# Last shared product from high and low parts, layer 0 moved ahead, and a new order of VectorE's work

## The edit

The shared product of the last quarter takes three float32r passes: rT is kept as r_hi and r_lo, down_w as dn_hi and dn_lo, in the memory of xin, h, rT and dn. ScalarE writes the high parts, VectorE subtracts for the low ones, through four strips of the tiles sel and bd. Layer 0 is taken apart: for quarters 2 and 3 the transposed product with the logits goes before the loop or into quarter 0, the product of rows between the up blocks of quarters 0 and 1. ScalarE writes the Sinkhorn matrix a second time, transposed (kepT), and the column step reads that. The order of VectorE's units, adds and mixings changes, the first group's low rows go from GpSimd to VectorE, and all loops over quarters are written out.

```diff
-ABSORB = 8
+ABSORB = (8, 6, 8, 8)
...
+        with ExitStack() as shared_space:
+            xin = shared_space.enter_context(nc.sbuf_tensor("xin", [P, QT, D], F32))
+            rT = shared_space.enter_context(nc.sbuf_tensor("rT", [P, IC, GT * P], F32))
+            dn = shared_space.enter_context(nc.sbuf_tensor("dn", [P, IC, D], F32))
+            h = shared_space.enter_context(nc.sbuf_tensor("h", [P, 2, QT, D], F32))
+        dnr = [None, None]
+        rr = [None, None]
+        dnr[0] = sb("dn_hi", [P, IC, D], F32R)
+        rr[0] = sb("r_hi", [P, IC, GT * P], F32R)
+        rr[1] = sb("r_lo", [P, IC, GT * P], F32R)
+        dnr[1] = sb("dn_lo", [P, IC, D], F32R)
+        h_rest = sb("h_rest", [P, QT, D])
         x1 = sb("x1", [P, QT, D])
-        h = sb("h", [P, 2, QT, D])
         xpre = sb("xpre", [P, QT, P])
...
+        raw_a, raw_b = (a[:, :, :].rearrange("p a b -> p (a b)") for a in (sel, bd))
+        raw = [a[:, n * 512:n * 512 + 512] for a in (raw_a, raw_b) for n in range(2)]
...
+        lgr2 = flat(sel[:, :, :])[:, 0:QT * NH].rearrange("p (t n) -> p t n", t=QT)
+        lgrs = (lgr[:, :, :], lgr[:, :, :], lgr2, lgr[:, :, :])
...
+        kepT = KB[:, QT * NS * NS:2 * QT * NS * NS].rearrange("p (t j i) -> p t j i", t=QT, i=NS)
...
-        SKA = 5
+        SKR = 5
+        SKA = 7
         L0T = 2 * QT
         YT = 2 * NG
-        LOOPT = L0T + YT
-        RING = 2 * L0T + YT
+        RING = 2 * L0T + YT + QT
+        RINGS = (RING, RING + YT + 2 * QT, RING + 2 * YT + 3 * QT, 0)
+        AT_ROWS = (0, 1, 2, 3, YT + 2, YT + 3, YT + 6, YT + 7)
+        ROWS_IN = ((0,), (1,), (2,), (3,), (), (4, 5), (), (6, 7))
+        FILL = 6
...
-        ADV = (0, 2, 3, 0)
+        ADV = (0, 2, 2, 0)
...
+                    if q < 3:
+                        sp.wait_ge(lg_ps, QT * (q - 1) + t + 1)
+                    else:
+                        sp.wait_ge(T_ps, RINGS[0] + AT_ROWS[t] + 1)
...
+            fetch(2)
...
-            low_rows(0, 0)
+            diagonals(2)
+            pool.wait_ge(T_ev, 2 * L0T + YT)
+            pool.wait_ge(sk_ready, SKR + 3)
...
+            def turned(q, ring, t, n):
+                if t == 0:
+                    pe.wait_ge(bd_ok, q + 1)
+                pe.wait_ge(ld_xin[t], 16 * (q + 1))
+                b = ring_bank(ring, n)
+                for k in range(KC):
+                    i = mm(b[:, k * P:(k + 1) * P], xin[:, t, k * P:(k + 1) * P], bd[:, t, :], True, True)
+                i.then_inc(T_ps, 1)
+
+            def h_rows(ring, t, n):
+                mm(ring_bank(ring, n)[:, :], bd[:, t, :], xin[:, t, :], True, True).then_inc(T_ps, 1)
+
+            def logits(q, ring, t, n):
+                pe.wait_ge(T_ev, ring + n + 1)
+                if t == 0 and q == 3:
+                    pe.wait_ge(rt_ok, GT + LAYER0_AT + 1)
+                elif t == 0 and q:
+                    pe.wait_ge(lg_rd, q)
+                for k in range(KC):
+                    i = mm(lgp[:, t, :], hT[:, t % 2, k, :], wT[:, k, :], k == 0, k == KC - 1)
+                i.then_inc(lg_ps, 1)
+
             def layer0(q, ring):
-
...
-                h_T(0)
+                turned(q, ring, 0, 0)
                 for t in range(QT):
-                    h_rows(t)
+                    h_rows(ring, t, 2 * t + 1)
                     if t < QT - 1:
-                        h_T(t + 1)
-                    logits(t)
+                        turned(q, ring, t + 1, 2 * t + 2)
+                    logits(q, ring, t, 2 * t)
+
+            def logits_of(q, ring, first, end):
+                if first == 0:
+                    turned(q, ring, 0, 0)
+                for t in range(first, end):
+                    if t < QT - 1:
+                        turned(q, ring, t + 1, t + 1)
+                    logits(q, ring, t, t)
 
             def branch_T(q, ring, n):
...
+            logits_of(2, 2 * L0T + YT, 0, FILL - 1)
...
+                    if j == 0 and split:
+                        pe.wait_ge(dlo_ok, IC)
+                        pe.wait_ge(rlo_ok, (g + 1) * IC)
                     for c in range(IC):
-                        i = mm(SB[t % 2][:, :], rT[:, c, j * P:(j + 1) * P], dn[:, c, :], c == 0, c == IC - 1)
+                        if split:
+                            for m, (a, x) in enumerate(PARTS):
+                                i = mm(SB[t % 2][:, :], rr[x][:, c, j * P:(j + 1) * P], dnr[a][:, c, :],
+                                       m + c == 0, m + c == IC + 1)
+                        else:
...
+                        if prepares and g == 1:
+                            for t in ROWS_IN[c]:
+                                h_rows(ring, t, AT_ROWS[t])
...
                     for j in range(GT):
-                        if prepares and (g, j) == (1, LAYER0_AT):
-                            pe.wait_ge(gate_rd, NG * (q + 1) + 1)
-                            layer0(q + 2, ring + YT)
+                        if q == 0 and (g, j) == (1, LAYER0_AT):
+                            pe.wait_ge(gate_rd, NG + 1)
+                            logits_of(3, ring + YT + QT, 0, QT)
...
+                if j < GT - 1:
+                    logits_of(2, 2 * L0T + YT, FILL - 1 + j, FILL + j)
+            pe.wait_ge(X_ev, GT - 1)
+            for q in range(NQ - 1):
+                quarter(q, RINGS[q], True, q < NQ - 2)
+            quarter(NQ - 1, 0, False, False, True)
 
         @block.scalar
         def _(act):
...
             def sink_kernel(q):
                 sink(q, 3, kep, lz[:, :, :, :], ACT.Exp)
+                sink(q, 3, kepT, lzT, ACT.Exp)
 
             def sink_absorb(q):
                 sink(q, 4, lns[:, :, :, :], uv[:, :, :, :], ACT.Ln)
                 sink(q, 5, kep, lz[:, :, :, :], ACT.Exp)
+                sink(q, 5, kepT, lzT, ACT.Exp)
...
-                        nc.scalar.activation(rT[:, c, :], UB[c % 2][:, :], ACT.Relu).then_inc(U_ev, 1)
-                        act.wait_ge(U_ev, n + 3)
-                        nc.scalar.activation(rT[:, c, :], rT[:, c, :], ACT.Square).then_inc(r_ok, 1)
+                        if more:
+                            nc.scalar.activation(rT[:, c, :], UB[c % 2][:, :], ACT.Relu).then_inc(U_ev, 1)
+                            act.wait_ge(U_ev, n + 3)
+                            nc.scalar.activation(rT[:, c, :], rT[:, c, :], ACT.Square).then_inc(r_ok, 1)
+                        else:
+                            m = g * IC + c
+                            if m >= 4:
+                                act.wait_ge(rlo_ok, m - 3)
+                            nc.scalar.activation(raw[m % 4], UB[c % 2][:, :], ACT.Relu).then_inc(U_ev, 1)
+                            act.wait_ge(U_ev, n + 3)
+                            nc.scalar.activation(raw[m % 4], raw[m % 4], ACT.Square).then_inc(sq_ok, 1)
+                            act.wait_ge(sq_ok, m + 1)
+                            copy(rr[0][:, c, :], raw[m % 4]).then_inc(r_ok, 1)
+                        if splits and g == 0:
+                            copy(dnr[0][:, c, :], dn[:, c, :]).then_inc(dhi_ok, 1)
                         if c == GATES_AT:
                             act.wait_ge(gate_ps, NG * q + g + 1)
...
+            for j in range(GT):
+                act.wait_ge(X_ps, j + 1)
+                copy(x1T[0][:, :, j * P:(j + 1) * P], UB[j % 2][:, :].rearrange("p (k n) -> p k n", k=KC)).then_inc(X_hi, 1)
+                if FILL + j < QT:
+                    turned(2, 2 * L0T + YT, FILL + j, FILL + j)
+                if FILL + j == QT:
...
-                served(q, 3)
-                step(v.tensor_tensor(kt[:, :, :, :], kep, uv[:, 0, :, :].unsqueeze(3).to_broadcast([P, QT, NS, NS]), ALU.mult))
-                step(v.tensor_reduce(red[:, 1, :, :], kt[:, :, :, :].rearrange("p t i j -> p t j i"), AX.X, ALU.add))
+                served(q, 4)
+                step(v.tensor_tensor(kt[:, :, :, :], kepT, uv[:, 0, :, :].unsqueeze(2).to_broadcast([P, QT, NS, NS]), ALU.mult))
+                step(v.tensor_reduce(red[:, 1, :, :], kt[:, :, :, :], AX.X, ALU.add))
...
-                    return v.tensor_tensor(kt[:, t, :, :], kep[:, t, :, :], uv[:, 0, t, :].unsqueeze(3).to_broadcast(full), ALU.mult)
+                    return v.tensor_tensor(kt[:, t, :, :], kepT[:, t, :, :], uv[:, 0, t, :].unsqueeze(2).to_broadcast(full), ALU.mult)
...
-                    return v.tensor_reduce(red[:, 1, t, :], kt[:, t, :, :].rearrange("p t i j -> p t j i"), AX.X, ALU.add)
+                    return v.tensor_reduce(red[:, 1, t, :], kt[:, t, :, :], AX.X, ALU.add)
...
+            def low_row(t):
+                s = slice(t * P, (t + 1) * P)
+                dve.wait_ge(X_hi, t + 1)
+                hold()
+                v.tensor_tensor(x1T[1][:, :, s], UB[t % 2][:, :].rearrange("p (k n) -> p k n", k=KC), x1T[0][:, :, s],
+                                ALU.subtract).then_inc(X_ev, 1)
+
+            def split_low(g, c):
+
+                def low():
+                    m = g * IC + c
```

(141 more changed lines are left out.)

107 lines of the change are left out of this document (34 added, 73 removed).

## What the kernel has to compute

```python
# x: (128, 32, 512) float32 = 4096 rows of 512; rows with the same batch entry share a 32x32 weight
# layer 0
h = einsum('bct,bcd->bdt', x, W[cond])                      # a 32x32 product along the 32 rows
n = h * rsqrt(mean(h * h) + eps)
Hres = sinkhorn_log(n @ W_res.T + base, num_iters=50)       # 4x4 for each row
Hpre, Hpost = softmax(n @ W_pre.T + ..), softmax(n @ W_post.T + ..)
x = x + Hres' @ h_streams + (sum(Hpre * h_streams) @ W_branch) * Hpost
# layer 1
a = x @ w_eff.T                                             # w_eff: quantized weight and LoRA
r = relu(a @ up_w) ** 2                                     # 512 -> 1024
shared = r @ down_w                                         # 1024 -> 512
routed = (a @ fc1_w @ expert_w * (sum of top-2 of a @ gate_w)) @ fc2_w
x = x + layernorm(shared + routed) * gamma + beta
```

## Where the time went without the edit

| what | us |
|---|---|
| time, median of 3 runs (lowest, highest) | 810.4 (805.9, 810.41) |
| the profiled execution: its own time, and its span | 807.39, 805.6 |
| busy in the span: TensorE, VectorE | 711.4, 615.0 |
| busy in the span: ScalarE, GpSimd | 289.0, 373.7 |
| TensorE busy from 163 to 186 us (first mixing) | 3.32 |
| TensorE and VectorE busy from 231 to 282 us (51 us, quarter 0) | 35.89, 49.56 |
| the longest wait of TensorE in that stretch, for VectorE's add of the routed part | 15.1 |
| TensorE and VectorE busy from 395 to 446 us (51 us, quarter 1) | 46.10, 49.56 |
| TensorE and VectorE busy from 691 to 731 us (40 us, last quarter) | 40.00, 9.40 |

### One profiled run, no edit

How to read it: one execution, slowest core, us unless ns; L and a number is a source line. 1 busy time by engine, 2 the same in 40 slices (tenths; PEclk the granted TensorE clock), 3 DMA queues, 4 the chain that set the end, 5 groups by cost and what they waited for, 6 DMA issues and landing times.

```text
span 805.6 us, 11719 instructions
## 1 busy us (share of the span) xinstructions
PE 711.4 (88%) x2810; PEld 469.4 (58%) x2810; DVE 615.0 (76%) x3104; ACT 289.0 (36%) x572; POOL 373.7 (46%) x466
## 2 busy tenths in 40 slices
PE   5899989117992999999988999999989999999994
PEld 3774458115751676657645767566557557656751
DVE  7898999999999979659999796889998935700000
ACT  2362335113310454435214535252145135225321
POOL 3013355028140881149247831384488269334624
PEclk9999988757996899999998999999999999999998
DMA  7302033000003010011020110120001012000001
GB/s 221 145 5 101 0 102 135 0 0 2 0 2 117 27 53 14 2 39 66 0 102 32 36 39 0 39 66 1 13 28 40 27 40 66 1 13 14 27 13 39
DMA packets 20178, 33.61 MB, mean 42 GB/s; under 512 B 3976, under 2 KB 5128, under 8 KB 20128
## 3 DMA queue, kind: packets, MB, share of 16 engines
q1 hardware_dynamic: 20128, 33.06, 12.2%
HBM read 24.66 MB, written 8.39 MB: 41 GB/s over the span
## 4 chain that ended last, share of the span: by engine, by line
PE 47%; DVE 30%; issue 12%; POOL 6%; ACT 2%; DVEq 1%; DMA 1%; POOLq 0%; SPq 0%; ACTq 0%
PE sb L528 19%; PE ub L528 10%; PE rb L528 10%; PE tb L528 6%; DVE uv L1194 5%; DVE red L1193 4%; DVE x L1164 4%; DVE uv L1189 4%; DVE red L1187 3%; DVE kt L1185 3%; DVE kt L1191 3%; PE ub L671 1%; POOL x1T_lo L441 1%; POOL ybr L402 1%; DVEq L1201 1%
## 5 line engine op out<-in xcount | busy, mean ns | idle before, releaser
L528 PE MATMUL sb<-dn,rT 128*128 128x512 f32 x512 | 234.1, 600 | 21.4 <-DVE z L1270 21.4
L528 PEld LDWEIGHTS sb<-dn,rT 128*128 128x128 f32 x512 | 95.9, 193 | 119.9 <-issue 93.5
L1164 DVE SCALAR_TENSOR_TENSOR x<-h,coef,x 128x128 f32<-128x128 f32 x448 | 149.5, 386 | 0.2
L363 POOL TENSOR_TENSOR held<-none 128x1 f32<-128x1 f32 x68 | 16.0, 236 | 249.7 <-ACT junk L889 165.6
L1270 DVE SCALAR_TENSOR_TENSOR z<-sb,rts 128x512 f32<-128x512 f32 x32 | 21.6, 674 | 107.5 <-issue 87.7
L1193 DVE TENSOR_REDUCE red<-kt 128x16 f32<-128x64 f32 (+1 forms) x356 | 81.8, 267 | 1.7 <-DVE kt L1191 0.3
L528 PE MATMUL ub<-x1T_hi,w_hi 128*128 128x512 f32 x256 | 72.4, 405 | 1.8 <-ACT x1T_hi L767 1.0
L441 POOL TENSOR_TENSOR x1T_lo<-hT,x1T_hi 128x512 fp32r<-128x512 f32 x32 | 46.6, 1462 | 59.2 <-ACT hT L767 59.2
L1194 DVE RECIPROCAL uv<-red 128x16 f32<-128x16 f32 (+1 forms) x356 | 71.8, 239 | 1.2
L1189 DVE RECIPROCAL uv<-red 128x16 f32<-128x16 f32 (+1 forms) x356 | 71.6, 239 | 0.0
L528 PE MATMUL ub<-x1T_hi,w_lo 128*128 128x512 f32 x256 | 69.3, 393 | 0.0
(11 more groups left out here) (196 smaller groups left out, 1237.7 us busy)
## 6 DMA issues: line engine op xcount, KB each, us to landing
xin<-in_x_dram SPq DMA_DIRECT2D x32, 256.0 KB, 4.4
x<-in_x_dram SPq DMA_DIRECT2D x32, 256.0 KB, 2.7
out_dram<-x SPq DMA_DIRECT2D x32, 256.0 KB, 2.0
dn<-in_L_ffn_up_w_dram SPq DMA_DIRECT2D x1, 2048.0 KB, 10.9
dn<-in_L_ffn_down_w_dram SPq DMA_DIRECT2D x1, 2048.0 KB, 10.6
h<-in_L_cond_weight_dram SPq DMA_DIRECT2D x1, 1024.0 KB, 8.2
z<-in_L_ffn_fc_w_dram SPq DMA_DIRECT2D x2, 512.0 KB, 8.9
rT<-in_L_cond_weights_dram SPq DMA_DIRECT2D x4, 64.0 KB, 4.9
```

Of the source, the lines that this page charges most:

```text
L528: return nc.tensor.matmul(o, lhsT=l, rhs=r, start=start, stop=stop)
L1164: v.scalar_tensor_tensor(xs, src, c, xs, ALU.mult, ALU.add).then_inc(mix, 1)
```

## Expected

TensorE and VectorE were taken to limit the first two quarters in turn, TensorE alone the last. Layer 0 14, earlier add 4, Sinkhorn 5 + 3 and last quarter 6 sum to 32 us: 810 becomes 778 us, range 766 to 793.

## Timing with the edit

The edit saved 4.4% of the run time.

The changed kernel takes 773.12 us (median of 4 runs, 771.43 to 774.74) against 808.9 us of the kernel before beside it: a ratio of 0.9562, 95% interval 0.9523 to 0.9601, or 35.8 us less. The measured time lies inside the forecast range around 778 us, but most terms of the forecast do not hold, as the stages show.

The account below looks back on a forecast made before the run.

Parts of the forecast that it names:

- the 32 us of the sum: Whole kernel: 14 + 4 + 5 + 3 + 6 = 32 us less, so 810 becomes 778 us.
- the split of the shared product: Last quarter: 11.4 us less from cheaper matmuls, minus waits of 4 and 1 us for low parts; 6 us remain.
- The earlier add: VectorE's add moved earlier shortens TensorE's wait of 15.1 us; about 4 us less.
- the slack: Quarters 0 and 1: VectorE has little slack, so layer 0 counts 14 us and the earlier add about 4 more.
- Layer 0: TensorE work moved out: 2 us less in quarter 0, 14 us less in quarter 1, counted as 14 us in all.
- The 1.84 us: Layer 0: TensorE time the forecast gave for one tile, with one tile every 2.65 us.
- Sinkhorn's column sum: Column sum falls from 267 ns to the row sum's 217: 5 us less in quarter 0, some 3 us later.
- VectorE's pause of 8.2 us: Last quarter: VectorE's 8 us pause mostly used up by eight more subtractions, some 0.7 us each.
- The forecast's 1 us of waiting in the last group: Last quarter, second half: the shared product waits 1 us for low parts.
- The forecast's way to slower: VectorE's new order delays rows and low parts 5 us or more per quarter, instruction fetches stall: 820 us; slower 0.02.

## Review

### Why the time was right and most of its parts were not

The measured time, 773.1 us, lies 5 us below the forecast of 778 and the change of 35.8 us is near the 32 us of the sum. The largest cause of the gain is the order of VectorE's work, which the forecast priced at a sixth of its worth; the split of the shared product, which it counted as a gain, costs time. The errors went opposite ways: some 20 us too little for the add against about 3.5 us too much for layer 0, 5.6 for the column sums and 9.9 for the split. So the number was hit by luck; what was right are the costs of single instructions and the place of layer 0's gain.

1. **The earlier add: forecast 4 us, measured 16.8 us alone and 24 us with the absorb step. This is the main cause.** The forecast knew TensorE's wait of 15.1 us for VectorE's add and took only 4 us for it, and the only reason it gives nearby is that VectorE has little slack. With only the add moved ahead of the Sinkhorn units the kernel before fell from 808.2 to 791.4 us. With add and absorb step put back behind the units the changed kernel rose from 773.1 to 797.3 us, and waits of 13.7, 4.0 and 3.3 us were there. The add frees a PSUM bank; VectorE needs 0.7 us for it, and in the kernel before it started that add at 260.4 us, 29 us after the one before it (231.3 us), with Sinkhorn between, whose result TensorE wanted only a group later. In group 1 VectorE was busy for 68.4 of 91.0 us, so the Sinkhorn work had room there. With only the add moved it was busy for 76.2 of the same 91.0 us; in the changed kernel it was busy for 85.2 of 91.7 us, and with add and absorb step put back for 71.4 of 90.1 us. The failed step is the slack: around the wait there was indeed little (VectorE busy for 49.6 of 51 us), but what counts is the room in the group to which the work could move.

VectorE's late add in the kernel before, then quarter 0's group 1 before and after (PE, PEld, DVE, ACT, POOL):

```profile
260.44 0.63 DVE L1270 SCALAR_TENSOR_TENSOR z<-sb,rts 128x512 f32<-128x512 f32 x1
```

```profile
272.30:363.34 91.04, 89.52 (x410) 62.23 (x409) 68.39 (x384) 41.10 (x86) 43.28 (x49) 1.00 0.09 30
```

```profile
250.97:342.66 91.69, 91.18 (x409) 63.51 (x409) 85.16 (x528) 41.71 (x87) 43.12 (x49) 0.98 0.16 53
```

2. **The absorb step after unit 6: not in the sum.** In this step ScalarE takes the logarithm of Sinkhorn's factors and writes the matrix anew, in the middle of VectorE's units. With the add early and the step still after unit 8, ScalarE waited 8.8 us for VectorE and held up the copies of the next rows; the first group of quarter 0 took 74.6 us. With the step after unit 6 it took 67.6 us, as in the changed kernel (67.1 us). That the whole time falls with it is not shown: the runs with both lay between 785.3 and 790.4 us, below all of the early add alone (791.1 to 792.3 us), but the kernel before beside them was faster too, and the ratio of the medians is the same.

3. **Layer 0: forecast 14 us, some 10 to 11 us by the stages.** As forecast nearly all of it is in quarter 1 (group 1: 92.0 us with only the order changed, 80.9 us with the whole change) and nothing in quarter 0 (91.0 and 91.7 us): the logits of quarter 3 take 1.79 us a tile there, not 1.5, and eight products of rows fill the rest. In quarter 1's group TensorE was busy for 12.3 us less (77.1 against 89.4), and it waits 3.8 us (2.6 for an add, 1.2 for ScalarE), where it waited 1.5 us before. With the adds put back late the group took 80.6 us, so its gain does not hang on the order in group 0. The 1.84 us that the forecast calls a tile's time on TensorE is one piece of it: TensorE was busy for 18.4 of 19.0 us in that stretch, that is for nearly all of the 2.65 us per tile. Its sum used the 2.65 us, so the term is not touched. No run had layer 0 alone, so this part stands on stages compared between kernels.

4. **Sinkhorn's column sum: forecast 8 us, measured 2.4 us.** This is the time of the kernel before with only the transposed matrix, 803.6 against 806.0 us. The cost of one sum was right: 267 ns before, 216 ns after. The share that lasts was not. The first Sinkhorn's sums are of the smaller shape, 255 ns before and 209 after: the 50 of them up to the absorb step fell from 10.8 to 8.7 us, and a wait for ScalarE, which has one exponential more to write (1.7 instead of 0.3 us with the transposed matrix alone), takes most of that back. The first groups of quarters 0 and 1 became 2.3 and 3.0 us shorter, but the second groups of quarters 1 and 2 became 2.4 and 1.6 us longer (93.3 and 71.3 us); what in them took it back was not tried. The Trainium skill, page "SBUF — State Buffer", section "Door 1: The DMA port swizzle", says that accesses which step to a new line of 16 bytes each time pay more; the column sum read with a step of 16 bytes and the trace agrees, with 255 against 210 ns.

5. **The split of the shared product: forecast 6 us less, measured 3.9 us more (3.4 us by the stages).** With that product whole again and all else as changed the kernel took 769.2 us against 773.1. The cheap part was right: 5.44 us a tile instead of 6.87. The price was too small at three places. TensorE waits 8.6 us for the last low part, not 4. VectorE makes eight of them among the last mixings, and ends 37.8 us after the group's start instead of 33.5. The forecast let VectorE's pause of 8.2 us take most of them up, but 3.7 us of it stayed idle; the eight cost 6.9 us and not 5.6; and the mixing itself was busy for 26.7 us instead of 23.0. Its steps are slow while GpSimd works, in the kernel before too (585 ns each from 681 to 691 us, where GpSimd stopped, and 355 ns behind it), and with the pause shortened it seems that more of them fall into that time. After the pause TensorE's granted clock is 0.51 for 3.6 us, so the first tile takes 7.38 us. And the low parts of down_w in quarter 2, which the forecast left out, come with 2.3 us (72.9 against 70.6 us for that group). Against 8.0 us lost in the two groups stand 4.5 us won in the last one. With the split in the last group only, the 8.6 us wait was gone and the group before it fell from 71.7 to 66.8 us. The forecast's 1 us of waiting in the last group came as said.

The profile lines of the mixing in that stretch, for VectorE, from 643 to 656 us (while GpSimd multiplies in parallel) and from 657 to 666 us (after it stopped at 656.3 us):

```profile
L1236 DVE SCALAR_TENSOR_TENSOR x<-h,coef,x 128x128 f32<-128x128 f32 x17 | 9.3, 611 | 0.0
...
L1236 DVE SCALAR_TENSOR_TENSOR x<-h,coef,x 128x128 f32<-128x128 f32 x17 | 4.8, 342 | 0.0
```

One step costs 611 ns in the first and 342 ns in the second. The Trainium skill, page "GPSIMD Engine Reference", section "Specifications", has GpSimd and VectorE share their SBUF interfaces and contend where a VectorE instruction has two SBUF inputs; this step has two, and the trace agrees.

The parts that were measured add up to about 24 (order) + 10.5 (layer 0) + 2.4 (sums) - 3.9 (split) = 33 us of 35.8; they overlap, and about 3 us are in no experiment. One candidate is the start: it was 4.1 us shorter in the profiled run, but another run of the same start was 1 us longer than before, so this cannot be credited to the change. The forecast's way to slower, stalled instruction fetches, did not show: from 184 us on TensorE has a single wait of 0.7 us in the changed kernel that no other engine ended.

### What to carry to other kernels

When an engine waits for a short instruction of another that is in the middle of long work, take nearly the whole wait as the gain of moving the short one ahead (here 20.0 us of waits gave 16.8 us), provided that the long work has room in a later stretch: read its busy share there, not beside the wait. Before a product is made cheaper by operands in parts, look at when the engine that makes the parts is free; a 1.4 us saving a tile was lost to one 8.6 us wait. In the group where that engine is idle the same split won 4.5 us, of which the low parts of the weights took 2.3 us back one quarter earlier.

### What the hardware showed that was not expected

Executions of one program differ by up to 8.4 us here. How the preparation can take part in that is seen in the traces of the changed kernel and of the one with the split in the second group only, which are the same program up to the last quarter: the first up product starts at 183.9 us in one and at 189.0 us in the other. The stretch from 100 to 118 us, of the first and of the second (the granted clock is the third number from the end), and what VectorE waited for in each from 60 to 165 us:

```profile
100.00:118.00 18.00, 14.06 (x64) 8.37 (x63) 15.43 (x95) 7.14 (x17) 9.45 (x9) 1.00 0.28 96
```

```profile
100.00:118.00 18.00, 16.82 (x56) 9.59 (x55) 12.24 (x91) 6.60 (x15) 5.34 (x6) 0.81 0.02 4
```

```profile
DVE lz L1206 <- ACT lns L895: 1.3, 1, 1.3
```

```profile
DVE lz L1207 <- ACT lns L896: 5.4, 1, 5.4
```

The second is 1.7 us behind already at 100 us, after a granted clock of 0.83 against 0.91 from 60 to 80 us. With the clock at 0.81 instead of 1.00 from there TensorE's preparation products fall back by 3.3 us more. ScalarE copies them in order and reaches its logarithm 5 us later (117.8 against 112.8 us), and VectorE's Sinkhorn, which sets the start of the first group, waits 4.1 us longer for it. So TensorE's clock moves a stretch in which VectorE is the limit, through ScalarE's order. The Trainium skill, page "TensorE: Matmul & The Clock Gate", section "What's actually happening", has the array run at one of two clocks, 1.2 or 2.4 GHz; the trace agrees with its granted clocks of 0.51 and 1.00 in the last quarter, where one piece takes 0.43 and 0.23 us, and a mean of 0.81 is then a mixture of the two.
